# Combining stage of a graph network: one root of the norm for two groups, phi(q) joined five groups late

### Which function is being tuned?

```python
y_tok = ybuf[idx, pos_g] * (prb * kept)[:, None]
y = jnp.nan_to_num(y, nan=0.0, posinf=10000.0, neginf=-10000.0)
x = x + y                                  # x2, stored
xn = _layernorm(x)                         # (x - m) / sqrt(v + 1e-5)
hp = (xn @ W1.T).reshape(n, nh, nf)        # attention over edges
q = jax.nn.elu(xn @ wq + bq) + 1.0         # linear attention, phi(q)
```

### What does the change do?

The mean and variance of two groups are kept side by side (128x8 in place of 128x4), and VectorE computes the root once behind every second group. norm(g) of ScalarE waits for the root of the pair and takes its part of it. qe and qr get two buffers, queries(g) runs on VectorE five groups late instead of three, and ScalarE's wait before it refills them is one group looser. x1 has six buffers instead of five, and SyncE stores q one turn later. The order of ScalarE's and of TensorE's loop is as it was.

```diff
-    NX, NY, NL, NH = 5, 6, 4, 3
+    NX, NY, NL, NH = 6, 6, 4, 3
+    B = 2
+    BJ = B * J
...
-        qe = sb(c, nc, "d_qe", [P, KC, GROUP])
-        qr = sb(c, nc, "d_qr", [P, KC, GROUP])
+        qe = sb(c, nc, "d_qe", [P, 2, KC, GROUP])
+        qr = sb(c, nc, "d_qr", [P, 2, KC, GROUP])
...
-            for g in range(G + 3):
+            for g in range(G + 4):
...
-                if g >= 3:
-                    sp.wait_ge(S["qt"], g - 2)
+                if g >= 4:
+                    sp.wait_ge(S["qt"], g - 3)
...
             def query(g, n):
                 act.wait_ge(S["mq"], KC * g + n + 1)
-                after(act, S["qt"], g)
-                act.activation(qe[:, n, :], pq[n][:, :], ACT.Exp, bias=bq[:, n:n + 1])
+                after(act, S["qt"], g - 1)
+                act.activation(qe[:, g % 2, n, :], pq[n][:, :], ACT.Exp, bias=bq[:, n:n + 1])
...
             def norm(g):
-                act.wait_ge(S["rs"], g + 1)
+                act.wait_ge(S["rs"], g // B + 1)
...
-            def scales(g):
-                after(v, S["xl"], g - 1)
-                inverse_root(v, step, rs[:, g % 2], ve[:, g % 2], nt)
-                v.scalar_tensor_tensor(nb[:, g % 2], mv[:, g % 2, :, 0], -1.0, rs[:, g % 2], ALU.mult, ALU.mult).then_inc(S["rs"], 1)
+            def scales(n):
+                after(v, S["xl"], (n - 1) * B)
+                step.then(v.tensor_scalar(ve[:, n % 2], mv[:, n % 2, :, 1], LN_EPS, None, ALU.add))
+                inverse_root(v, step, rs[:, n % 2], ve[:, n % 2], nt)
+                v.scalar_tensor_tensor(nb[:, n % 2], mv[:, n % 2, :, 0], -1.0, rs[:, n % 2], ALU.mult, ALU.mult).then_inc(S["rs"], 1)
 
             for g in range(G):
                 combine(g)
-                scales(g)
-                if g > 2:
-                    queries(g - 3)
-            for g in range(G - 3, G):
+                if g % B == B - 1:
+                    scales(g // B)
+                if g > 4:
+                    queries(g - 5)
+            for g in range(G - 5, G):
                 queries(g)
```

More of the change, by code:

```diff
@@ L1772, in combine_and_project @@
         bq = sb(c, nc, "d_bq", [P, KC])
-        qe = sb(c, nc, "d_qe", [P, KC, GROUP])
-        qr = sb(c, nc, "d_qr", [P, KC, GROUP])
+        qe = sb(c, nc, "d_qe", [P, 2, KC, GROUP])
+        qr = sb(c, nc, "d_qr", [P, 2, KC, GROUP])
         q_t = sb(c, nc, "d_q", [P, 2, KC, GROUP])
-        nt = sb(c, nc, "d_nt", [P, J])
+        nt = sb(c, nc, "d_nt", [P, BJ])
         wh = sb(c, nc, "d_wh", [P, KC, EW])
@@ L1781, in combine_and_project @@
         stats = sb(c, nc, "d_stats", [P, J, 6])
[L1782 to L1785, removed]
+        mv = sb(c, nc, "d_mv", [P, 2, BJ, 2])
+        ve = sb(c, nc, "d_ve", [P, 2, BJ])
+        rs = sb(c, nc, "d_rs", [P, 2, BJ])
+        nb = sb(c, nc, "d_nb", [P, 2, BJ])
         pt = [ps(c, nc, f"d_pt{n}", [P, KC, P]) for n in range(2)]
@@ L1832, in _ @@
                     store_hp(g - 2)
-                if g >= 3:
-                    sp.wait_ge(S["qt"], g - 2)
-                    sp.dma_start(T["pq"][(g - 3) * P:(g - 2) * P, :], q_t[:, (g - 3) % 2].rearrange("p k n -> p (k n)"))\
-                        .then_inc(qo[(g - 3) % 2], 16)
+                if g >= 4:
+                    sp.wait_ge(S["qt"], g - 3)
+                    sp.dma_start(T["pq"][(g - 4) * P:(g - 3) * P, :], q_t[:, g % 2].rearrange("p k n -> p (k n)"))\
+                        .then_inc(qo[g % 2], 16)
             for sems, n in ((x2o, NX), (xno, NL), (hpo, NH), (qo, 2)):
@@ L1921, in query @@
                 act.wait_ge(S["mq"], KC * g + n + 1)
-                after(act, S["qt"], g)
-                act.activation(qe[:, n, :], pq[n][:, :], ACT.Exp, bias=bq[:, n:n + 1])
-                act.activation(qr[:, n, :], pq[n][:, :], ACT.Relu, bias=bq[:, n:n + 1]).then_inc(S["qe"], 1)
+                after(act, S["qt"], g - 1)
+                act.activation(qe[:, g % 2, n, :], pq[n][:, :], ACT.Exp, bias=bq[:, n:n + 1])
+                act.activation(qr[:, g % 2, n, :], pq[n][:, :], ACT.Relu, bias=bq[:, n:n + 1]).then_inc(S["qe"], 1)
             def norm(g):
-                act.wait_ge(S["rs"], g + 1)
+                act.wait_ge(S["rs"], g // B + 1)
                 after(act, xno[g % NL], 16 * (g // NL))
                 after(act, S["pt"], (g - NL + 1) * J)
+                a = g % B * J
                 for j in range(J):
-                    o = act.activation(xl_t[:, g % NL, j], x1_t[:, g % NX, j], ACT.Identity, bias=nb[:, g % 2, j:j + 1],
-                                       scale=rs[:, g % 2, j:j + 1])
+                    o = act.activation(xl_t[:, g % NL, j], x1_t[:, g % NX, j], ACT.Identity, bias=nb[:, g // B % 2, a + j:a + j + 1],
+                                       scale=rs[:, g // B % 2, a + j:a + j + 1])
                 o.then_inc(S["xl"], 1)
@@ L1995, in combine @@
                 for j in range(J):
-                    i = v.bn_aggr(mv[:, g % 2, j, :], stats[:, j, :])
+                    i = v.bn_aggr(mv[:, g // B % 2, g % B * J + j, :], stats[:, j, :])
                 step.then(i)
-                step.then(v.tensor_scalar(ve[:, g % 2], mv[:, g % 2, :, 1], LN_EPS, None, ALU.add))
             def queries(g):
@@ L2002, in queries @@
                 after(v, qo[g % 2], 16 * (g // 2))
-                v.scalar_tensor_tensor(q_t[:, g % 2], qe[:, :, :], 1.0, qr[:, :, :], ALU.min, ALU.add).then_inc(S["qt"], 1)
-            def scales(g):
-                after(v, S["xl"], g - 1)
-                inverse_root(v, step, rs[:, g % 2], ve[:, g % 2], nt)
-                v.scalar_tensor_tensor(nb[:, g % 2], mv[:, g % 2, :, 0], -1.0, rs[:, g % 2], ALU.mult, ALU.mult).then_inc(S["rs"], 1)
+                v.scalar_tensor_tensor(q_t[:, g % 2], qe[:, g % 2], 1.0, qr[:, g % 2], ALU.min, ALU.add).then_inc(S["qt"], 1)
+            def scales(n):
[3 more added lines that the diff above has]
+                v.scalar_tensor_tensor(nb[:, n % 2], mv[:, n % 2, :, 0], -1.0, rs[:, n % 2], ALU.mult, ALU.mult).then_inc(S["rs"], 1)
             for g in range(G):
                 combine(g)
-                scales(g)
-                if g > 2:
-                    queries(g - 3)
-            for g in range(G - 3, G):
+                if g % B == B - 1:
[3 more added lines that the diff above has]
+            for g in range(G - 5, G):
                 queries(g)
```

### What did one profiled run look like?

The page is one execution under the profiler, slowest core; times in us unless marked ns, Lnnn a source line. Parts: engine busy times, 40 slices in busy tenths (PEclk is TensorE's granted clock), DMA queues, the critical chain, the costliest instruction groups (busy, mean ns, idle before and its releaser), DMA issues. The chain is left out here.

```text
span 4777.6 us, 51441 instructions
## 1 busy us (share of the span) xinstructions
PE 3426.2 (72%) x14805; PEld 2537.6 (53%) x14805; DVE 2903.3 (61%) x8282; ACT 1559.5 (33%) x3628; POOL 1958.8 (41%) x1953
## 2 busy tenths in 40 slices
PE   6867656657988999687759985977662000699998
PEld 5655535544665666444437774866551000656666
DVE  7889948861133122499958996758776998800001
ACT  2268833331122122377743331323332000022221
POOL 0066647777750000377747630027542442022221
PEclk9977768878999999899979997989996555599999
DMA  7889868743135122488957754768885887021110
GB/s 245 289 301 321 295 177 271 245 158 110 36 90 157 36 63 63 141 284 278 274 183 235 230 169 166 245 215 301 294 279 206 283 282 234 10 74 59 59 53 29
DMA packets 302140, 888.49 MB, mean 186 GB/s; under 512 B 64870, under 2 KB 113355, under 8 KB 296737
## 3 DMA queue, kind: packets, MB, share of 16 engines
q1 hardware_dynamic: 203200, 637.69, 38.9%
q0 software_dynamic: 93184, 221.17, 16.5%
q10 hardware_dynamic: 5472, 26.15, 1.3%
HBM read 452.11 MB, written 442.68 MB: 187 GB/s over the span
## 5 line engine op out<-in xcount | busy, mean ns | idle before, releaser
L1693 PE MATMUL m_py<-m_w,m_ht 128*112 128x256 f32 x1856 | 405.4, 379 | 0.0
L1677 PE MATMUL m_ph<-m_xt,m_w 128*128 128x448 f32 x928 | 367.4, 555 | 36.4 <-ACT m_xt L1726 28.1
L979 POOL DMA_INDIRECT e_msg<-t_z,k_lane_i x235 | 245.2, 1043 | 335.3 <-POOLq L92 227.0
L1848 POOL DMA_INDIRECT d_yg<-t_y,k_from x160 | 168.5, 1053 | 502.8 <-POOLq L92 454.1
L1693 PEld LDWEIGHTS m_py<-m_w,m_ht 128*112 128x112 f32 x1856 | 326.1, 177 | 69.9
L2509 DVE TENSOR_TENSOR n_yt<-n_py,n_b 128x1024 f32<-128x1024 f32 x20 | 24.5, 1225 | 530.5 <-PE n_py L2474 530.5
L1731 ACT ACTIVATE m_ht<-m_ph,m_b 128x448 f32<-128x448 f32 x224 | 133.2, 635 | 642.4 <-PE m_ph L1677 418.7
L1750 DVE TENSOR_SCALAR m_ht<-m_ph,m_b 128x448 f32<-128x448 f32 x224 | 145.5, 680 | 296.6 <-PE m_ph L1677 294.8
L2296 PE MATMUL s_pc<-s_cnt,k_ones 128*128 128x7 f32 (+1 forms) x26 | 7.7, 368 | 437.1 <-DVE s_cnt L2318 400.8
L1100 POOL DMA_INDIRECT e_msg<-t_hp,k_src_pos x235 | 243.3, 1035 | 136.3 <-DVE e_run L1222 71.3
L1743 DVE TENSOR_TENSOR m_yt<-m_py,m_b 112x1024 f32<-112x1024 f32 x56 | 68.3, 1220 | 376.7 <-PE m_py L1693 375.5
(11 more groups left out here) (405 smaller groups left out, 8965.2 us busy)
## 6 DMA issues: line engine op xcount, KB each, us to landing
t_sums<-e_run SPq DMA_DIRECT2D x94, 660.0 KB, 3.9
t_sel<-g_row SPq DMA_DIRECT2D x40, 1026.0 KB
f_s<-t_sums SPq DMA_DIRECT2D x47, 660.0 KB
t_hp<-f_hp SPq DMA_DIRECT2D x47, 645.0 KB, 3.3
t_sums<-e_run SPq DMA_DIRECT2D x47, 645.0 KB, 5.6
t_slots<-h_blank ACTq DMA_DIRECT2D x38, 672.0 KB
m_xe<-t_slots SPq DMA_DIRECT2D x56, 448.0 KB, 5.0
t_y<-m_yt SPq DMA_DIRECT2D x56, 448.0 KB
```

What stands on the lines that cost most here:

```text
L979: pool.indirect_dma_start(msg[:, i % NM, :], None, table, bass.IndirectOffsetOnAxis(ap=C["lane_i"][:, i, 0:1], axis=0)).then_inc(g_in[i % ...
L1677: i = pe.matmul(ph[f % 2][:, 0:NW], w1[:, k, c_, f * P:(f + 1) * P], xt[:, c_, :], start=(c_ == 0), stop=(c_ == KC - 1))
L1693: i = pe.matmul(py[b][0:R, j, :], ht[:, b, f, j * R:(j + 1) * R], w2[:, k, f, :], start=(f == 0), stop=(f == FC - 1))
L1848: pool.indirect_dma_start(yg_t[:, g % NY, j, :], None, T["y"], bass.IndirectOffsetOnAxis(ap=C["from"][:, g * J + j:g * J + j + 1], axis=0))\
```

### What were the times without the change?

| | before |
|---|---|
| time of the profiled execution | 4779.54 us |
| its span | 4777.6 us |
| granted TensorE clock, mean over the span | 0.865 |
| 2200 to 2300 us (inside the stage): TensorE busy | 80.55 us |
| VectorE busy | 94.98 us |
| ScalarE busy | 73.61 us |
| GpSimd busy | 78.31 us |
| granted clock, DMA share there | 0.98, 0.85 |

### What was predicted before the run?

The prediction took VectorE to bound the stage before and ScalarE's scale loop and query wait to stretch each pair to 28.7 us against 22.6; 104, 4, 8, 10 and 5 us were summed as about +126, 4910 us, range 4865 to 4938.

### Faster or slower?

The kernel now needs 2.9% more time.

The changed kernel takes 4925.97 us (median of four runs, 4918.0 to 4928.43) against 4783.8 us before: a ratio of 1.0292, 95% interval 1.0277 to 1.0307, 142 us more. The profiled execution has a span of 4924.0 us, 146.4 us more than before; the granted clock over the span is 0.851.

A forecast was written before the change was run, and what follows sets the result against it.

The forecast's parts named there:

- VectorE bounds the stage before, 11.3 us per group without a gap: Stage before: VectorE runs 11.29 us per group without a gap: 7.81 combining, 2.34 root, 1.14 until q is joined.
- the forecast's best case: ScalarE not holding VectorE back: 40 groups save 1.17 us each, less 10 us behind the last root, 4748 us; faster 0.04.
- The loop through scale, combine and root lies inside one turn, 16.2 us: Turn 2n-1: 1.72 us scale, 7.81 combine, 2.4 root, 0.1 hand-over, 4.2 from norm to next scale, 16.2 us.
- The even turn is stretched from 9.4 to 12.5 us by the wait for a joining that stands behind the next combine: Even turn: query(2n-1) waits for queries(2n-3) behind combine(2n+2), 10.8 us, then 1.7 us of exponential, relu and copies.
- 4910 against 4855: Whole kernel: 4910 us with scale loop and query wait both holding, 4855 us if only the scale loop held.
- First root 8 us later, one more turn of 10 us behind the last: Both ends of the stage: the first root comes 8 us later, and one more turn, 10 us, follows the last root.
- The pairs: 17 at 6.1 us, 104, and 4 for the first two: Pairs of groups: 28.7 us against 22.6, 17 pairs cost 104 us; first two, without the wait for queries, about 4.
- The sum: Total of pairs, first root, last turn and clock, given as about +126 us, 4910 us.
- A lower clock adds about 5 us: TensorE idles some 7 us per pair, so a lower granted clock may add about 5 us, an estimate without a row.

### Why the time rose, and why the forecast held

The main cause: ScalarE opens its turn g with the scale of group g+2, and the change made work of that same turn wait for what VectorE can compute only after this scale. It did so twice. The root of groups 2n and 2n+1 needs group 2n+1 combined, its scale opens turn 2n-1, and turn 2n-1 normalizes group 2n. And in the even turn 2n ScalarE's exponential waits for a joining of phi(q) that VectorE now runs behind the combining of group 2n+2, whose scale opens that turn. Two groups took 29.3 us against 22.6 before. With the scale moved one turn earlier and nothing else touched, the kernel took 4774.97 us instead of 4925.97, against 4789.01 for the kernel before, timed beside it: the rise is gone. With phi(q) joined four groups late, where no wait for it was left, the pair's root still cost 100 us, and without the pair's root the late joining alone cost 123 us.

Step by step:

- *VectorE bounds the stage before, 11.3 us per group without a gap.* It held: VectorE's waits there sum to 2 us. But GpSimd was almost as full, which the forecast left out: its two kinds of indirect DMA (gathering the experts' rows, scattering scores) with their issue gaps fill 295.5 of the 300 us from 2100 to 2400. That carries no part of the rise: in the changed kernel GpSimd waited for ScalarE for 80.1 of the same 300 us. It is what a repaired version meets: with the scale earlier a pair took 20.3 us at first, VectorE's own work, and about 22.4 us once GpSimd's lead was used up. So the forecast's best case, 4748 us with VectorE full throughout, was out of reach there: 4774.97 us was measured.
- *The loop through scale, combine and root lies inside one turn, 16.2 us.* It held in its parts: 1.75, 7.81 and 2.28 us, 0.20 for the hand-over, and 4.82 from norm to the next scale where 4.2 had been read from the kernel before. That makes 16.9 us. Of the 0.6 us more, 0.52 are a wait of ScalarE for TensorE's d_php matmuls, which ran at the lower clock there (below).
- *The even turn is stretched from 9.4 to 12.5 us by the wait for a joining that stands behind the next combine.* 12.42 us measured. Joining four groups late took this wait out and the kernel to 4889.38 us. That is 36.6 us, while the forecast had put 55 us on it (4910 against 4855): without the wait the even turn takes 10.5 us and not 9.4. ScalarE waits there 2.10 us for TensorE's query matmuls (d_pq), where it waited 1.14 before, behind matmuls at the lower clock.
- *Either loop is enough.* The forecast named the pair's root first and the joining as an addition. With a root for every group and the joining still five groups late the kernel took 4912.39 us, 14.8 us a turn: the joining alone, which the forecast had as the smaller part, cost more than the root alone (123 against 100 us). The two costs do not add up, since both loops contain the same scale and combine.
- *First root 8 us later, one more turn of 10 us behind the last.* Measured 7.8 and 9.5 us (first root 2001.57 to 2009.34 us; from the last root to the next stage's first gather 34.7 to 44.2 us).
- *The pairs: 17 at 6.1 us, 104, and 4 for the first two.* This was 12 us too small. The 19 pairs from the first to the last root took 549.2 us, 120.2 more than 38 turns of 11.29 us. The 17 took 29.3 us each and not 28.7, and the first two together cost 5.4 us over 2 times 22.6, not 4.
- *The sum.* The terms as given, 104, 4, 8, 10 and 5, make 131 us, and the forecast wrote 126: a slip of addition, the size of the clock's 5 us. And it counted a turn too many. The pair's first root stands behind group 1 and not behind group 0, so 19 pairs take the place of 39 turns, while the forecast set them against 38; the kernel before took 436.7 us from its first root to its last, 7.7 more than 38 turns of 11.29 us. So the stage grew by 7.8 + 9.5 + 120.2 - 7.7 = 129.8 us. That the forecast of 126 came so near is in part luck, as the turn too many and the pairs forecast too small cancel for the most part.
- *A lower clock adds about 5 us.* No row stood behind this term, and it was sized too small. In the stage 0.6 us in each of 17 pairs come with the lower clock, some 10 us of the 12 by which the pairs were too small. And the next stage, whose code is the same, took 437.1 us against 423.5 from its first gather to that of its fix-up rows, at a granted clock of 0.87 against 0.90. VectorE's wait there for TensorE's product q_pk grew by as much:

The waits of the kernel after in the next stage, 2602 to 3044 us; the same line before had 18.3 us in 53 waits:

```profile
DVE q_t L768 <- PE q_pk L696: 31.9, 59, 2.2
```

Together 129.8 + 13.6 us make 143.4 of the 146.4 us between the two profiled spans; the other 3 us are open. The next stage took 432.0 us with the scale earlier, 439.3 with the joining four groups late and 428.6 with a root for every group, at granted clocks of 0.88, 0.86 and 0.89: no order by what was changed, but the lower the clock, the longer the stage, in all five kernels. Why the clock was lower stays open, and each figure is from one execution.

### What carries over to other kernels?

When an engine is to batch work over several groups, list for every engine in the loop what its turn g opens with and what it waits for later in the same turn; a batch of two needs its last input one turn earlier than a batch of one, and the producer's prefetch distance has to grow with it. The same holds for deferring work with a fixed number of buffers. With two buffers, ScalarE can start the query part of group g-1 in turn g only when VectorE has joined group g-3; five groups late, that joining stands behind the combining of group g+2, whose scale opens this very turn. And a bound engine that is relieved hands the stage to the next full one; here, with GpSimd's DMA issue full, the repaired version won 14 us (4774.97 against 4789.01) where the forecast's best case had promised 36.

### What did the runs show of the hardware?

TensorE can pay for a pause with its clock. Timeline of TensorE in the changed kernel after a pause of 6.48 us, and later in the same pair:

```profile
2297.44 2.13 PE L1903 MATMUL d_php<-d_wh,d_tr 128*128 128x264 f32 x4 [6.48 <-ACT d_tr L1941]
...
2304.55 1.16 PE L1903 MATMUL d_php<-d_wh,d_tr 128*128 128x264 f32 x4 [0.30 <-ACT d_tr L1941]
```

From 2296 to 2302 us the granted clock is 0.50, the 1.2 GHz level, and the same four matmuls take 2.13 us instead of 1.16 at 1.00, the 2.4 GHz level. The Trainium skill, TensorE: Matmul & The Clock Gate, section What's actually happening, says that the array's clock is halved when the engine has been idle and given back by activity; the trace agrees, with 0.50 behind the pause and 1.00 from 2304 us on.

The length of a pause alone does not tell what follows it. In the next stage TensorE pauses at its q_pk matmuls ten times, for 2.59 to 2.70 us, in the kernel before as in the changed one. Two rows of before and three of after:

```profile
2569.78 1.13 PE L696 MATMUL q_pk<-q_wk,q_tr 128*128 128x256 f32 x4 [2.70 <-ACT q_tr L732]
...
2741.19 1.13 PE L696 MATMUL q_pk<-q_wk,q_tr 128*128 128x256 f32 x4 [2.60 <-ACT q_tr L732]
```

```profile
2736.74 2.08 PE L696 MATMUL q_pk<-q_wk,q_tr 128*128 128x256 f32 x4 [2.70 <-ACT q_tr L732]
...
2772.41 1.13 PE L696 MATMUL q_pk<-q_wk,q_tr 128*128 128x256 f32 x4 [2.60 <-ACT q_tr L732]
...
2880.07 2.07 PE L696 MATMUL q_pk<-q_wk,q_tr 128*128 128x256 f32 x4 [2.60 <-ACT q_tr L732]
```

In before all ten pauses are followed by four matmuls in 1.13 us, at a granted clock of 1.00 (from 2569 to 2573 us and from 2738 to 2742 us). In after five of the ten are followed by 2.07 or 2.08 us; the stretch from 2880 to 2882 us was granted 0.50. A pause of 2.70 us kept the clock in one kernel and lost it in the other, and in after pauses of 2.60 us did both. From the first of these pauses to the last the kernel before took 310.2 us and the changed one 324.1. So a stage that was not touched differed by some 14 us, which is to be kept in mind when a span is compared with a forecast of one stage.
